# States added by fp32 transposes with tokens on partitions, and the expert layer's normalised values scaled by ScalarE

## The diff under test

The states are added by fp32 transposes, 128 x 128 each, so that `psY` has tokens on partitions; the gate and its bias take the same layout, and the gated values are transposed back ahead of the output projection, with a copy by ScalarE between. The output projection, the seed and the addition of turn 1 of each chunk change places. The expert layer's normalised values are made by ScalarE as `scale * x + shift` instead of by VectorE; GpSimd makes the shift.

```diff
 def rstd_of(u):
     pool.wait_ge(S["var_ready"], u + 1)
-    pool.tensor_tensor(hve[:, :], hmv[:, 1:2], eps_col[:, :], ALU.add).then_inc(S["ve_h"], 1)
-    pool.wait_ge(S["ve_h"], u + 1)
-    pool.tensor_tensor(hrs[:, :], hve[:, :], half_neg[:, :], ALU.pow).then_inc(S["rstd_ready"], 1)
+    pool.tensor_tensor(hve[:, :], hmv[:, 1:2], eps_col[:, :], ALU.add)
+    pool.tensor_tensor(hnm[:, :], hmv[:, 0:1], minus_one[:, :], ALU.mult).then_inc(S["ve_h"], 1)
+    pool.wait_ge(S["ve_h"], 2 * u + 1)
+    pool.wait_ge(S["norm_done"], u + 1)
+    pool.tensor_tensor(hrs[:, :], hve[:, :], half_neg[:, :], ALU.pow).then_inc(S["ve_h"], 1)
+    pool.wait_ge(S["ve_h"], 2 * u + 2)
+    pool.tensor_tensor(hshift[:, :], hnm[:, :], hrs[:, :], ALU.mult).then_inc(S["rstd_ready"], 1)
...
+def hidden_norm(u):                                   # ScalarE
+    act.wait_ge(S["rstd_ready"], u + 1)
+    act.wait_ge(S["hT_done"], u + 1)
+    nc.scalar.activation(h_norm[:, :], psH[:, :], ACT.Identity, scale=hrs[:, 0:1], bias=hshift[:, 0:1]
+                         ).then_inc(S["norm_done"], 1)
+def copy_gated(c):                                    # ScalarE
+    act.wait_ge(S["gT_ready"], c + 1)
+    nc.scalar.activation(gated_T[:, :, :], psY[:, :].rearrange("p (k t) -> p k t", k=KD), ACT.Copy
+                         ).then_inc(S["gT_copied"], 1)
...
                         gelu(u, e)
+                        hidden_norm(u)
+                        if pr == 0:
+                            copy_gated(c)
...
 def add_up(u, before):
...
-            m = nc.tensor.matmul(psY[:, hd * CHUNK:(hd + 1) * CHUNK], ident[:, :], h_sb[:, 2 * before + k, hd],
-                                 start=False, stop=True, skip_group_check=True)
+            for q in range(TPC):
+                m = nc.tensor.matmul(psY[:, q * DIM + hd * P:q * DIM + (hd + 1) * P],
+                                     h_sb[:, 2 * before + k, hd, q * P:(q + 1) * P], ident[:, :],
+                                     is_transpose=True, start=False, stop=True, skip_group_check=True)
...
-def seed():
+def seed(c):
+    if c is not None:
+        pe.wait_ge(S["mo_copied"], c + 1)
+    for q in range(TPC):
+        for hd in range(KD):
+            m = nc.tensor.matmul(psY[:, q * DIM + hd * P:q * DIM + (hd + 1) * P], x_conv[:, hd, q * P:(q + 1) * P],
+                                 diagD[:, hd, :], start=(q * DIM % CHUNK == 0 and hd == 0), stop=True,
+                                 skip_group_check=True)
...
+def transpose_gated(c):
+    pe.wait_ge(S["y_gated"], c + 1)
     for hd in range(KD):
-        m = nc.tensor.matmul(psY[:, hd * CHUNK:(hd + 1) * CHUNK], diagD[:, hd, :], x_conv[:, hd], start=True, stop=True)
+        for q in range(TPC):
+            m = nc.tensor.transpose(psY[:, hd * CHUNK + q * P:hd * CHUNK + (q + 1) * P],
+                                    gated[:, q, hd * P:(hd + 1) * P], ident[:, :])
...
                 elif name[:4] == "gate":
-                    project(psB[:, :], [W_in_sb[:, k, DIM + hd * P:DIM + (hd + 1) * P] for k in range(KD)], xT_in, "gate_ready")
+                    for half in range(2):
+                        q = hd * 2 + half
+                        for k in range(KD):
+                            m = nc.tensor.matmul(psB[:, half * DIM:(half + 1) * DIM], xT_in[:, k, q * P:(q + 1) * P],
+                                                 W_in_sb[:, k, DIM:2 * DIM], start=(k == 0), stop=(k == KD - 1))
...
                         transpose_h(u)                # TensorE's turn
+                        if pr == 1:
+                            project_out(c)
                         spread_C(s + 1, pr * 2 + 1, 1, half, g)
                         pe.wait_ge(S["y_copied"], u + 1)
                         transpose_x(u + 1)
-                        if pr == 1:
-                            pe.wait_ge(S["mo_copied"], c + 1)
-                            seed()
-                        add_up(u, 1 - pr % 2)
+                        if pr != 1:
+                            add_up(u, 1 - pr % 2)
                         spread_C(s + 2, state[0], 0, par, g)
...
                         if pr == 0:
-                            project_out(c)
+                            transpose_gated(c)
+                        if pr == 1:
+                            seed(c)
+                            add_up(u, 1 - pr % 2)
                         up(u + 1, e_up)
...
                             hidden_stats(u)           # VectorE's turn
+                            times_C(u, pr * 2, 0, half)
+                            if pr == 0:
+                                gate(c, ahead)
                             if pr == 1:
                                 copy_mo(c)
-                            times_C(u, pr * 2, 0, half)
...
                             times_C(u, pr * 2 + 1, 1, half)
-                            if pr == 0:
-                                gate(c, ahead)
-                            hidden_norm(u)
```

More of the change, by code:

```diff
@@ L53 @@
 END_BUFS = 4
-CONSTS = 23
+CONSTS = 24
 class Chain:
@@ L129, in build_program @@
         half_neg = sb("half_neg", [P, 1])
+        minus_one = sb("minus_one", [P, 1])
         mean_var = sb("mean_var", [P, TILES, 2])
@@ L166, in build_program @@
         dtx = scan_area.take(KD, CHUNK)
-        gate_silu = [scan_area.take(KD, CHUNK)]
+        gate_silu = [scan_area.take(TPC, DIM)]
         dt_sb = [scan_area.take(KD, CHUNK)]
         FIRST = -(-scan_area.at // DIM)
-        gate_silu.append(scan_area.take(KD, CHUNK))
+        gate_silu.append(scan_area.take(TPC, DIM))
         dt_sb.append(scan_area.take(KD, CHUNK))
@@ L178, in build_program @@
         mid = scan_more.take(KD, CHUNK)
-        gated = scan_more.take(KD, CHUNK)
+        gated = scan_more.take(TPC, DIM)
         bc_f = scan_more.take(CHUNK)[0:PARTS * BC, :]
@@ L184, in build_program @@
         mo_stage = sb("mo_stage", [P, KD * CHUNK])
+        gated_T = sb("gated_T", [P, KD, CHUNK])
+        b_gate_rep = sb("b_gate_rep", [P, DIM])
         end_area = Carve(area, TILES * DIM)
@@ L224, in build_program @@
         hve = sb("hve", [P, 1])
+        hnm = sb("hnm", [P, 1])
+        hshift = sb("hshift", [P, 1])
         held = sb("held", [P, 1])
@@ L241, in build_program @@
             bc_taken dt_ready bcp_ready soft_taken soft_exp soft_ready dtx_ready seed_done B_stored B_loaded0 B_loaded1 repC_ready
-            exp_done dbx_done scan_done hC_done sum_done y_gated out_ready mo_copied mo_stored
+            exp_done dbx_done scan_done hC_done sum_done y_gated gT_ready gT_copied out_ready mo_copied mo_stored
             xin_loaded xin_T xT_copied h_ready bn_done var_ready ve_h rstd_ready norm_done hT_done gelu_done
@@ L261, in build_program @@
             (b_out_rep[:, :], everywhere(b_out)),
+            (b_gate_rep[:, :], everywhere(b_in[DIM:2 * DIM])),
         ]
@@ L446, in _ @@
             pool.memset(half_neg[:, :], -0.5).then_inc(S["pool_consts"], 1)
+            pool.memset(minus_one[:, :], -1.0).then_inc(S["pool_consts"], 1)
             pool.memset(h_norm[:, :], 0.0).then_inc(S["pool_consts"], 1)
@@ L585, in _ @@
             act.sem_inc(S["gelu_done"], 1)
+            act.sem_inc(S["norm_done"], 1)
             def decay_of(s, n, k, g, par):
@@ L678, in _ @@
                             gate_silu_of(c, half)
+            copy_gated(CHUNKS)
             with act.Fori(MAMBA_TURNS, FFN_TURNS) as u:
@@ L823, in add_up @@
                     for hd in range(KD):
-                        m = nc.tensor.matmul(psY[:, hd * CHUNK:(hd + 1) * CHUNK], ident[:, :], h_sb[:, 2 * before + k, hd],
-                                             start=False, stop=True, skip_group_check=True)
+                        for q in range(TPC):
+                            m = nc.tensor.matmul(psY[:, q * DIM + hd * P:q * DIM + (hd + 1) * P],
+                                                 h_sb[:, 2 * before + k, hd, q * P:(q + 1) * P], ident[:, :],
+                                                 is_transpose=True, start=False, stop=True, skip_group_check=True)
                 m.then_inc(S["sum_done"], 1)
-            def seed():
+            def seed(c):
[6 more added lines that the diff above has]
+                                             skip_group_check=True)
+                m.then_inc(S["seed_done"], 1)
+            def transpose_gated(c):
+                pe.wait_ge(S["y_gated"], c + 1)
                 for hd in range(KD):
-                    m = nc.tensor.matmul(psY[:, hd * CHUNK:(hd + 1) * CHUNK], diagD[:, hd, :], x_conv[:, hd], start=True, stop=True)
-                m.then_inc(S["seed_done"], 1)
+                    for q in range(TPC):
+                        m = nc.tensor.transpose(psY[:, hd * CHUNK + q * P:hd * CHUNK + (q + 1) * P],
+                                                gated[:, q, hd * P:(hd + 1) * P], ident[:, :])
+                m.then_inc(S["gT_ready"], 1)
             def project(dst, weights, src, done):
@@ L845, in task @@
```

(23 more changed lines are left out.)

## What the kernel has to compute

```python
# Mamba: per batch, over time
x_conv = silu(causal_conv(x_ssm));  dt = softplus(x_conv @ W_dt + b_dt)
h = h * exp(dt * A) + (dt * x_conv) * B        # [channels, 16 states]
y = einsum('bdn,bn->bd', h, C) + x_conv * D    # sum over the states
y = y * silu(x_gate);  out = y @ W_out + b_out # then + x, layer norm
# experts
h = x @ w1[e] + b1[e]
h = gelu(layernorm(h) * ln1_g[e] + ln1_b[e])
y = h @ w2[e] + b2[e]
```

## Where the time went without the edit

| | us |
|---|---|
| time before, median of 3 runs (2192.53 to 2196.43) | 2194.58 |
| the profiled execution's own time | 2194.33 |
| its span in the trace | 2192.6 |
| VectorE (DVE) busy | 1870.3 (85%) |
| TensorE (PE) busy | 1637.4 (75%) |
| ScalarE (ACT) busy | 1308.7 (60%) |
| GpSimd (POOL) busy | 1067.3 (49%) |

### Profiler output for the unedited kernel

One profiled execution on the slowest core, in us unless ns is written; L12 is line 12 of the kernel. 1 busy time (PEld: TensorE's weight loads), 2 busy tenths in 40 slices (PEclk: granted clock), 3 DMA queues, 4 the chain that ended last, 5 costly groups with the idle time before them and its releaser, 6 DMA issues. The chain is left out here.

```text
span 2192.6 us, 27505 instructions
## 1 busy us (share of the span) xinstructions
PE 1637.4 (75%) x5288; PEld 860.6 (39%) x5289; DVE 1870.3 (85%) x2815; ACT 1308.7 (60%) x2119; POOL 1067.3 (49%) x885
## 2 busy tenths in 40 slices
PE   4334589999999998999999999999999999500000
PEld 4333144544444454444445444444445445200000
DVE  6444689989999999999989899989989894289999
ACT  3222157766686777767676767767676774333333
POOL 3555544444443444444344434444444442377775
PEclk9999689999999999999999999999999999755555
DMA  7832422222222222222222222222222221344443
GB/s 208 273 118 109 172 87 77 71 86 73 77 74 86 75 71 86 73 77 73 87 73 67 83 77 72 80 79 82 67 83 77 72 77 60 100 133 144 148 154 123
DMA packets 144220, 213.93 MB, mean 98 GB/s; under 512 B 26470, under 2 KB 112358, under 8 KB 144121
## 3 DMA queue, kind: packets, MB, share of 16 engines
q1 hardware_dynamic: 126988, 170.96, 23.8%
q0 software_dynamic: 12288, 33.57, 4.6%
q10 hardware_dynamic: 4848, 8.56, 1.1%
HBM read 148.21 MB, written 64.82 MB: 97 GB/s over the span
## 5 line engine op out<-in xcount | busy, mean ns | idle before, releaser
L481 POOL TENSOR_TENSOR area<-area,more 128x1024 f32<-128x1024 f32 x258 | 608.1, 2357 | 696.6 <-DVE area L1059 694.9
L593 ACT ACTIVATE area<-area,A_sb 128x512 f32<-128x512 f32 x516 | 343.8, 714 | 273.3 <-DVE area L1059 273.0
L824 PE MATMUL psY<-area,ident 128*128 128x512 f32 x1032 | 485.7, 615 | 0.0
L1059 DVE TENSOR_TENSOR_SCAN area<-area 128x512 f32<-128x512 f32 x256 | 327.1, 1337 | 41.3 <-POOL area L481 13.7
L1059 DVE TENSOR_TENSOR_SCAN area<-area,h_last 128x512 f32<-128x512 f32 x256 | 347.6, 1417 | 11.9 <-PE psY L824 11.6
L1075 DVE TENSOR_TENSOR area<-area,psC 128x1024 f32<-128x1024 f32 x256 | 308.3, 1204 | 15.6 <-DVE hstats L1080 13.7
L797 PE MATMUL psH<-w_sb,ffn_xT 128*128 x556 | 267.8, 604 | 36.5 <-DVE h_norm L1089 34.6
L824 PEld LDWEIGHTS psY<-area,ident 128*128 128x128 f32 x1032 | 195.3, 198 | 206.5 <-issue 206.5
L807 PE MATMUL psX<-w_sb,h_T 128*128 x1024 | 256.0, 393 | 2.1 <-issue 1.5
L615 ACT ACTIVATE h_T<-psT,be_T,g_T 128x128 f32<-128x128 f32 x552 | 207.5, 456 | 6.2 <-issue 4.6
L807 PEld LDWEIGHTS psX<-w_sb,h_T 128*128 128x128 f32 x1024 | 184.6, 190 | 52.0 <-issue 32.0
(11 more groups left out here) (176 smaller groups left out, 2400.6 us busy)
## 6 DMA issues: line engine op xcount, KB each, us to landing
more<-B_rows_d SPq DMA_DIRECT2D x130, 512.0 KB, 3.7
xin<-sorted_x SPq DMA_DIRECT2D x140, 128.0 KB, 2.0
sorted_y<-y_out SPq DMA_DIRECT2D x138, 128.0 KB, 1.9
area<-xnT_d SPq DMA_DIRECT2D x18, 512.0 KB
mamba_d<-mo_stage SPq DMA_DIRECT2D x17, 512.0 KB, 2.8
area<-L_attn_x SPq DMA_DIRECT2D x8, 1024.0 KB
xnT_d<-w_sb ACTq DMA_DIRECT2D x16, 512.0 KB
w_sb<-L_ffn_w SPq DMA_DIRECT2D x16, 512.0 KB
```

Of the source, the lines that this page charges most:

```text
L481: pool.tensor_tensor(inflow[:, k], dtx, B_rep[par][:, k].rearrange("p (a t) -> p a t", a=1).to_broadcast([P, KD, CHUNK]), ALU.mult).then_i ...
L593: e = nc.scalar.activation(decay[:, k, hd], dt_sb[par][:, hd], ACT.Exp, scale=A_sb[:, hd, n:n + 1])
L824: m = nc.tensor.matmul(psY[:, hd * CHUNK:(hd + 1) * CHUNK], ident[:, :], h_sb[:, 2 * before + k, hd], start=False, stop=True, skip_group_c ...
L1059: a = V.tensor_tensor_scan(h_sb[:, buf, hd], decay[:, k, hd], inflow[:, k, hd], start, ALU.mult, ALU.add)
```

## Forecast, written ahead of the run

VectorE was taken to bound the state stage: 104 us less there and perhaps 20 us of idle time recovered, against 24 us at chunk boundaries and a few us on ScalarE, net about 97 us; 2098 us expected, between 2055 and 2145.

## On the chip

Change in run time: +7.3%.

The kernel after the change takes 2355.09 us (median, 2348.68 to 2362.34) against 2195.19 us before: a ratio of 1.0725, 95% interval 1.0706 to 1.0745. It is about 160 us slower. I had forecast 2098 us.

The account below looks back on a forecast made before the run.

Parts of the forecast that it names:

- 128 x 0.81 us less on VectorE: State stage: taking the 0.81 us normalisation out of each of 128 VectorE turns saves 104 us.
- VectorE's busy share of 95%: State stage: VectorE, busy 475.01 us between 500 and 1000 us, is the bound, idling only about 0.6 us per turn.
- a few us because ScalarE normalises behind its Gelu: ScalarE's turn: normalising behind the Gelu, with a longer chain in the ten expert-only turns, costs a few us in all.
- ScalarE's load: State stage: a 128x512 activation of about 0.69 us raises it to some 80 to 85%, not taking over the bound.
- GpSimd's longer sequence: GpSimd's turn: it gets two more one-column operations, for which no cost was given.
- This TensorE time only removes part of VectorE's idle time: TensorE's turn: 1.8 us less per turn was mostly not what ended VectorE's wait; it recovers perhaps 20 us of idle time.
- The additions: TensorE's turn: 3.60 us as eight records become sixteen transposes of about 1.7 us, 1.8 us less.
- the forecast 20 us: VectorE's idle time: perhaps 20 us of it recovered through TensorE's shorter additions.
- The new order at the chunk boundary: Chunk boundary: seed and addition follow one another behind the output copy, the next scan waits; about 1.5 us per chunk, 24 us.
- the strongest way to the other side: TensorE, idler and in transposes, runs most of the stage at the lower clock: about 2230 us; slower overall had chance 0.09.

## Afterwards

### Why the prediction was wrong

The prediction was 2098 us, from the removal of 0.81 us of VectorE work in each of 128 turns. The measured time is 2355.09 us against 2195.19, 160 us slower.

**The main cause.** It is the move of the normalisation to ScalarE. With it put back on VectorE, and everything else of the change kept, the kernel took 2244.16 us: 111 of the 160 us came back. The same move alone, in the kernel before, took 2255.76 us, a loss of some 59 us where a gain of 104 had been forecast. It gained nothing on VectorE and made TensorE wait. Why it costs more beside the rest of the change (111 us) than without it (59 us) was not isolated; averaged over six iterations of the main loop, 4.9 us per chunk of the 111, some 78 us, lie in the first two turns of a chunk, where the gate and the output projection also wait for TensorE.

**"128 x 0.81 us less on VectorE": this step failed, and its true size is zero.** I took VectorE's busy share of 95% for work that bounds the turn. Part of that busy time is a scan that stands still while GpSimd computes an inflow: four scans take 4.81 us alone, but in a turn of the kernel before 6.08 us and, in the changed kernel without GpSimd's shift, where they begin earlier, 6.80 us, and in both they end 6.96 us behind the start of the inflow, which itself takes 2.35 us. The same holds for every one of the 86 scans of the kernel before that start inside a running inflow: wherever they start in it, they end 1.08 to 1.09 us behind its end. The normalisation ran inside these 2.35 us and cost nothing. With it cut to 64 of its 512 columns, 0.34 instead of 0.81 us and so 60 us less work, the kernel before took 2194.17 us against 2194.36, a ratio of 1.0 (0.9983 to 1.0017). The page "GPSIMD Engine Reference" of the Trainium skill, section "1. Specifications", names such a contention: GpSimd shares its SBUF interfaces with VectorE and contends with VectorE's instructions that have two SBUF inputs (or run in a 2-port mode). This agrees with the trace: the scan reads decay and inflow from SBUF and is held, while the normalisation, which reads its tile from PSUM, takes 0.81 us beside an inflow.

**What the move cost instead: "a few us because ScalarE normalises behind its Gelu" was the mis-sized term.** The normalised values now pass from VectorE's variance over four operations of GpSimd, not two, and through ScalarE's turn before TensorE may start the next up projection. ScalarE's load, forecast at 80 to 85%, was 150.91 of 211.12 us, 71%: it was late, not full. TensorE's wait for them went from 34.6 to 274.0 us between 300 and 2000 us. Not all of that is the move's: with the normalisation back on VectorE it was still 93.6 us. TensorE's additions then come late for VectorE, most of all at the gate, where it waited 92.7 us in 16 chunks; with the normalisation back on VectorE this was 45.8 us, and with TensorE's loop written out 41.7 us, so both have a part in it. GpSimd's longer sequence, to which the prediction gave no time, cost about 42 us (36 by the ratios to the kernel before, timed beside each): without the shift the changed kernel took 2313.32 us. It pushes the inflow into the scan the other way round: the scan begins first, the inflow takes 3.38 instead of 2.35 us, and the second scan waits 2.17 us for it in three of eight turns. The place of the normalisation in ScalarE's own turn made no difference: ahead of the Gelu instead of behind it the kernel took 2351.8 us, and ScalarE waited 345.8 instead of 115.8 us for GpSimd's shift. Each of the ten expert-only turns, in which nothing hides the longer way, went from 5.2 to 6.6 us, with GpSimd's shift or without it; 14 us in all, which the prediction had in the same few us. How the 111 us split further between GpSimd's sequence and ScalarE's lateness was not isolated.

**The jump back of TensorE's loop, which the prediction did not see.** Where eight fp32 records stood there are now sixteen transposes, and an iteration has 760 matmul records, not 577. At each of the seven jumps back TensorE issued nothing for about 4.5 us (31.6 us in all, 0.2 us each before), and the down projection behind it ran at the lower clock (granted 0.50; 3.77 instead of 1.99 us). With the loop written out the changed kernel took 2309.46 us, 46 us less, and the waits were gone. Part of this overlaps with the main cause: with the normalisation back on VectorE the same seven waits came to 18.8 us. The Trainium skill, page "Runtime: NRT & Kernel Launch", section "Instruction fetch mechanics", says that a taken branch whose target is not in the window of fetched code has to wait for a fetch; it gives TensorE 2048 instructions of room. The trace agrees in that the packets of one instruction queue rose from 7 to 77, and that code without a jump fetched 59 of them and showed no such wait; that the room is the limit was not measured.

**"This TensorE time only removes part of VectorE's idle time": that idle time went, and came back elsewhere.** The additions fell from 3.60 to 1.91 us per turn, about as the sum had them. With the normalisation on VectorE, the gate in its old place and TensorE's loop written out, the scans' waits for them fell from 24.3 to 0.8 us, near the forecast 20 us; but the kernel took 2206.54 us, still 0.57% above before (0.39 to 0.75). The later output projection took it back: VectorE's wait ahead of the copy of its result rose from 3.8 to 27.8 us, 1.4 us in the second turn of each chunk. The new order at the chunk boundary had been put at 1.5 us per chunk, 24 us, because the next scan would wait for the seed and the addition. The size is right and the reason is not: it was this copy that waited, and that the two sizes agree is luck.

**The clock as the strongest way to the other side: it fell, but it is not the loss.** The mean granted clock of an iteration fell from 1.00 to 0.94, so most of it still ran at the upper of the two levels (2.4 GHz), and TensorE, busy 167.23 of 211.12 us, did not set the turn by its work. The fall does not come from the move of the normalisation: over all 128 turns it was 0.98 before and 0.94 after the change, 0.94 again with the normalisation back on VectorE, where the kernel was 111 us faster, and 0.97 with the move alone in the kernel before. With the normalisation on VectorE, the gate in its old place and the loop written out, the same transposes ran at 0.94 to 0.97, and the kernel was within 0.6% of the old time. Where the clock was low it did cost time: after a wait of 2.82 us the up projection took 3.48 instead of 1.98 us (granted 0.56); after another wait, of 2.70 us, it took 1.98 us at 1.00. What decides between the two is not shown.

### What to carry to other kernels

A busy share says that an instruction had started, not that it got on: compare the duration of the same instruction with and without a neighbour on the engine that it contends with (here four scans, 4.81 us without GpSimd's inflow beside them and 6.08 us with it), before work that stands just ahead of it is counted as time. Work that lies in the shadow of such a hold is free where it is; moved to another engine, it brings that engine's order and one more link into the path of whoever waits for the result. To price it, shorten the instruction to a few columns where it stands and time that: here it gave the answer in one run.

### What was not expected of the hardware

A GpSimd operation on one column that met the start of a scan took 1.16 instead of 0.19 us, and the inflow behind it 3.38 instead of 2.35 us (timeline of the kernel after):

```profile
1032.45 2.45 DVE L1113 TENSOR_TENSOR_SCAN area<-area,h_last 128x512 f32<-128x512 f32 x2
1032.55 1.16 POOL L499 TENSOR_TENSOR hshift<-hnm,hrs 128x1 f32<-128x1 f32 x1
1033.67 3.38 POOL L488 TENSOR_TENSOR area<-area,more 128x1024 f32<-128x1024 f32 x1
...
1037.08 2.46 DVE L1113 TENSOR_TENSOR_SCAN area<-area,h_last 128x512 f32<-128x512 f32 x2 [2.17 <-POOL area L488]
```

So the hold works both ways, and which of the two goes first decides who stands still: here the order turned when VectorE became 0.81 us shorter and GpSimd's sequence two operations longer.
